# Three-product f16 sums in the first attention, shorter gate sums and a second load queue at the join, and another order in the second attention's turn

**Trace summary.** The page is one execution under the profiler, slowest core; times in us unless marked ns, Lnnn a source line. Parts: engine busy times, 40 slices in busy tenths (PEclk is TensorE's granted clock), DMA queues, the critical chain, the costliest instruction groups (busy, mean ns, idle before and its releaser), DMA issues. The chain is left out here.

```text
span 1713.8 us, 32687 instructions
## 1 busy us (share of the span) xinstructions
PE 1625.4 (95%) x12636; PEld 518.1 (30%) x12636; DVE 1224.6 (71%) x2620; ACT 1074.3 (63%) x1325; POOL 764.4 (45%) x467
## 2 busy tenths in 40 slices
PE   7899999999999999999599999999999999999996
PEld 3232333323232333322244432222222222222232
DVE  6767666675757666671467566889889898888965
ACT  2344544545454545444355546999999899998984
POOL 4578788878788788889324223000300030000012
PEclk8899999999999999999799985999999999999998
DMA  5100000000000000000201460111211122111000
GB/s 118 32 14 14 8 14 14 7 20 8 14 13 14 7 11 17 8 20 7 34 4 47 110 144 2 25 25 25 44 25 25 25 52 37 29 25 25 2 2 25
DMA packets 76509, 46.88 MB, mean 27 GB/s; under 512 B 22270, under 2 KB 75202, under 8 KB 76354
## 3 DMA queue, kind: packets, MB, share of 16 engines
q1 hardware_dynamic: 75010, 43.55, 12.2%
q10 hardware_dynamic: 1344, 1.25, 0.2%
HBM read 25.66 MB, written 9.31 MB: 20 GB/s over the span
## 5 line engine op out<-in xcount | busy, mean ns | idle before, releaser
L1770 ACT ACTIVATE probs<-ps_e 128x1024 f32<-128x1024 f32 x512 | 522.6, 1025 | 61.4 <-PE ps_e L1870 43.5
L369 POOL TENSOR_TENSOR acc<-acc,probs 128x1024 f32<-128x1024 f32 (+3 forms) x256 | 503.5, 1967 | 76.6 <-ACT probs L422 55.0
L422 ACT ACTIVATE probs<-ps_e 128x1024 f32<-128x1024 f32 (+1 forms) x320 | 285.9, 902 | 371.0 <-PE ps_e L591 125.1
L2009 DVE TENSOR_REDUCE maxpart<-ps_r 128x1 f32<-128x512 f32 x722 | 454.2, 683 | 47.0 <-PE ps_r L1842 47.0
L1880 PE MATMUL ps_o<-probs,v 128*9 128x256 f32 (+1 forms) x3952 | 314.3, 390 | 1.3 <-ACT probs L1770 1.3
L608 PE MATMUL ps_o<-probs,v 128*64 128x512 f32 (+3 forms) x1280 | 309.6, 563 | 0.2 <-ACT pv_raw L429 0.2
L1870 PE MATMUL ps_e<-qrows,krows 62*128 62x512 bf16 x1024 | 298.5, 385 | 1.4 <-DMA qrows<-maxrow 1.0
L1842 PE MATMUL ps_r<-krows,qrows 60*128 60x512 bf16 x873 | 289.8, 394 | 2.5 <-DVE maxpart L2009 1.5
L698 DVE TENSOR_REDUCE maxpart<-ps_x 128x2 f32<-128x1024 f32 x192 | 234.5, 1222 | 75.0 <-PE ps_x L516 75.0
L1703 POOL TENSOR_SCALAR nrows<-krows 60x4096 bf16<-60x4096 bf16 x3 | 31.6, 10549 | 323.5 <-DMA krows<-k_rows 323.4
L701 DVE CUSTOM_DVE_ANT_0 masked<-ps_x,later 128x128 f32<-128x128 f32 (+3 forms) x256 | 115.0, 486 | 60.7 <-PE ps_x L516 59.6
(11 more groups left out here) (325 smaller groups left out, 1703.2 us busy)
## 6 DMA issues: line engine op xcount, KB each, us to landing
qrows<-q_rows SPq DMA_DIRECT2D x64, 192.0 KB
rbc<-rden SPq DMA_DIRECT2D x128, 64.0 KB, 2.1
q_rows<-parts_q SPq DMA_DIRECT2D x24, 128.0 KB, 2.4
k_rows<-parts_k SPq DMA_DIRECT2D x24, 128.0 KB, 2.4
krows<-k_rows SPq DMA_DIRECT2D x16, 192.0 KB, 5.0
w_rows<-parts_w SPq DMA_DIRECT2D x6, 256.0 KB, 2.6
qrows<-a_rows SPq DMA_DIRECT2D x64, 24.0 KB
qrows<-w_rows SPq DMA_DIRECT2D x64, 24.0 KB
```

The costliest lines, as they stand in the source:

```text
L369: pool.tensor_tensor(acc[:, u % 2, :, o:], acc[:, u % 2, :, o:], probs[:, turn % RING, :, o:], ALU.add)\
L422: act.activation(probs[:, turn % RING, :, o:], ps_e[:, turn % 2, :, o:], ACT.Exp, scale=1.0 / math.sqrt(D0))\
L1770: act.activation(probs[:, HG * (turn % 2) + hh], ps_e[:, e % 2], ACT.Exp).then_inc(s_ex, 1)
L2009: dve.reduce_max(maxpart[:, at:at + 1], ps_r[:, k, :], AX.X).then_inc(s_bf[k], 1)
```

**Timings so far.**

| what | value |
|---|---|
| median time | 1714.67 us |
| profiled execution, its own time | 1715.76 us |
| its span | 1713.8 us |
| PE busy | 1625.4 us (95%) |
| DVE busy | 1224.6 us (71%) |
| ACT busy | 1074.3 us (63%) |
| POOL busy | 764.4 us (45%) |
| last nine adds of GpSimd in the first attention, from 798.40 us, one after the other | 19.05 us |
| one turn of the second attention, first value product to first value product, 1200.23 to 1204.91 us | 4.68 us |

**Computes.**

```python
x = _layernorm(x + _L0_attn_ref(x, ...))   # causal, 16 heads of 64, f32
x = _layernorm(x + _L0_ffn_ref(x, ...))    # 128 -> 512 -> 512 -> 512 -> 128
x = _layernorm(x + _L1_attn_ref(x, ...))   # 16 heads of 8, Gaussian bias from gates
x = _layernorm(x + _L1_ffn_ref(x, ...))    # 128 -> 128, low-rank delta

# _L0_attn_ref, of which the change touches v and the last line
v = jnp.einsum('bpm,hmd->bphd', x, V_w) + V_b
attn = jnp.einsum('bhqk,bkhd->bqhd', scores, v)
return jnp.einsum('bqhd,hdm->bqm', attn, O_w) + O_b

# _L1_attn_ref
c = _split_heads(jnp.tanh(mixed_q @ wfq + bfq + (glo @ wfg + bfg)))
p = jnp.sum(c * up[None], axis=-1)
z = jnp.sum(c * uz[None], axis=-1)
P = jax.nn.sigmoid(p) * key_len
Z = jax.nn.sigmoid(z) * key_len
G = -(j[None, None, None, :] - P[..., None]) ** 2 * 2.0 / Z[..., None] ** 2
probs = jax.nn.softmax(jnp.einsum('bhqd,bhkd->bhqk', q, k) / jnp.sqrt(D) + G)
```

**Modification.** In the first attention the value products and the output products become three products of f16 parts in place of one in f32 (the first pair's values and the last output product stay f32). GpSimd splits `wv` and `wo` once at the start. The context is scaled by GpSimd, rounded to f16 by ScalarE two turns later and its low part made by GpSimd one turn after that; the output product is planned four turns later than before. FFN weights are split first and then transposed as f16 parts, eight transposes in place of four, with one copy by ScalarE in place of two. `masked` becomes bf16.

In the join the sums over a head's features are made from two placements of the stationary columns in place of eight, so 16 matmuls in place of 64; the rows in DRAM are laid out by query chunk; the last load is shared by the queues of SyncE and ScalarE; 15 filler products in place of 17, and 3 in place of 4 in front of the next stage; the bf16 identity is made earlier, by GpSimd.

In the second attention the order of the blocks in a turn is changed, the difference block stands in front of the first scores, the last two blocks in front of the last value products, and ScalarE takes the positive part before the turn's first exp.

```diff
                     if ys[-1][0] == "wt":
-                        SPLIT[turn + 2] = ys[-1][1]
+                        HIGH[turn - 4] = ys[-1][1]
+                        SPLIT[turn - 3] = ys[-1][1]
+                        NORMED.append(turn + 2)
                     if ys[-1][0] == "sum":
                         SCALED[turn + 4] = ys[-1][1]
-                        due.setdefault(turn + 5, []).insert(0, ("yo", ys[-1][1]))
+                        CAST[turn + 6] = ys[-1][1]
+                        LOW[turn + 7] = ys[-1][1]
+                        due.setdefault(turn + 9, []).insert(0, ("yo", ys[-1][1]))
...
+            pool.wait_ge(s_ldw["v"], 16)
+            pool.tensor_copy(wv_part[0][:, :, :], wv[:, 2:, :]).then_inc(s_hw, 1)
+            pool.wait_ge(s_hw, 3)
+            pool.tensor_tensor(wv_part[1][:, :, :], wv[:, 2:, :], wv_part[0][:, :, :], ALU.subtract).then_inc(s_ws, 1)
+            pool.wait_ge(s_ldw["o"], 48)
+            pool.tensor_copy(wo_part[0][:, :, :], wo[:, :, :]).then_inc(s_hw, 1)
+            pool.wait_ge(s_hw, 4)
+            pool.tensor_tensor(wo_part[1][:, :, :], wo[:, :, :], wo_part[0][:, :, :], ALU.subtract).then_inc(s_ws, 1)
+
+            def weight_split(g):
+                pool.wait_ge(s_fh, g + 1)
+                pool.tensor_tensor(raw_part[:, 1, :], weight_rows(g), raw_part[:, 0, :], ALU.subtract).then_inc(s_fl, 1)
...
+            def context_low(u):
+                pool.wait_ge(s_ch, u + 1)
+                pool.tensor_tensor(ctxn_part[:, u % 2, 1, :], ctxn[:, :], ctxn_part[:, u % 2, 0, :], ALU.subtract)\
+                    .then_inc(s_cl, 1)
...
+            def context_high(u):
+                act.wait_ge(s_cx, u + 1)
+                if u >= 2:
+                    act.wait_ge(s_yp, AT["yo", u - 2] + 1)
+                act.activation(ctxn_part[:, u % 2, 0, :], ctxn[:, :], ACT.Copy).then_inc(s_ch, 1)
...
                 for t in range(4):
-                    mm = pe.matmul(out[:, t * P:(t + 1) * P], xt[:, (4 * g + t) * P:(4 * g + t + 1) * P],
-                                   wv[:, 2 * p:2 * p + 2, :].rearrange("m h d -> m (h d)"), start=True, stop=True)
+                    tokens = slice(t * P, (t + 1) * P)
+                    if p == 0:
+                        mm = pe.matmul(out[:, tokens], xt[:, (4 * g + t) * P:(4 * g + t + 1) * P],
+                                       wv[:, 0:2, :].rearrange("m h d -> m (h d)"), start=True, stop=True)
+                        continue
+                    for m, (x_at, w_at) in enumerate(((0, 0), (0, 1), (1, 0))):
+                        w = wv_part[w_at][:, 2 * p - 2:2 * p, :].rearrange("m h d -> m (h d)")
+                        mm = pe.matmul(out[:, tokens], x_part[:, g, x_at, tokens], w, start=m == 0, stop=m == 2)
...
-                    pe.wait_ge(s_cx, i + 1)
-                    last = pe.matmul(ps_y[:, :], wo[:, i // NQ, :], ctxn[:, i % 2, :], start=True, stop=True)
+                    pe.wait_ge(s_cl, i + 1)
+                    if i == 0:
+                        pe.wait_ge(s_ws, 4)
+                    for m, (w_at, c_at) in enumerate(((0, 0), (0, 1), (1, 0))):
+                        last = pe.matmul(ps_y[:, :], wo_part[w_at][:, i // NQ, :], ctxn_part[:, i % 2, c_at, :],
+                                         start=m == 0, stop=m == 2)
...
             for m in (1, 0):
-                for j in range(NJ):
-                    if m == 1 and j % 2 == 0:
-                        pe.wait_ge(s_ca, j // 2 + 1)
+                for odd in range(2):
                     for t in range(4):
+                        if m == 1 and odd == 0:
+                            pe.wait_ge(s_ca, t + 1)
+                        j = 2 * t + odd
                         mm = pe.matmul(ps_g[m][32 * t:32 * t + 32, 0:JB],
-                                       slide[:, m, t, NJ - 1 - j:5 * NJ - 1 - j],
-                                       cgate[:, j * JB:(j + 1) * JB], start=j == 0, stop=j == NJ - 1,
+                                       slide[:, m, 1 - odd:1 - odd + 2 * H1],
+                                       cgate[:, j * JB:(j + 1) * JB], start=odd == 0, stop=odd == 1,
                                        skip_group_check=True)
                 mm.then_inc(s_pp, 1)
-            keep_busy(ps_t, 17)
+            keep_busy(ps_t, 15)
...
+            act.wait_ge(s_dg, 16 * GATE_STORES)
+            load_g(act, 0, (1,))
...
-            return [("max", first + n) for n in (0, 3, 2, 1, 4, 5, 6, 7) if first < NU * BU]
+            return [("max", first + n) for n in (0, 3, 5, 2, 7, 4, 1, 6) if first < NU * BU]
...
-                    turns.append([place(op) for op in ops[:2]] + [place(op, bank) for op in extra] + [place(op) for op in ops[2:]])
+                    turns.append([place(op) for op in ops[:3]] + [place(op, bank) for op in extra] + [place(op) for op in ops[3:]])
...
+                for op in TURNS[turn]:
+                    if op[0] == "max" and op[1] in DIFF:
+                        positive(op[1])
                 for hh in range(HG):
                     exps(HG * turn + hh)
-                    for op in TURNS[turn][2 * hh:2 * hh + 2]:
-                        if op[0] == "max" and op[1] in DIFF:
-                            positive(op[1])
...
             for turn, ops in enumerate(TURNS):
-                rest = list(ops)
+                special = [op for op in ops if op[0] != "max"]
+                blocks = [op for op in ops if op[0] == "max"]
+
+                def maxima(first, last):
+                    for op in blocks[first:last]:
+                        ring(op)
+
+                maxima(0, 1)
                 for hh in range(HG):
                     scores(turn, hh)
-                    for op in rest[:1]:
-                        ring(op)
+                    if hh < HG - 1:
+                        maxima(2 * hh + 1, 2 * hh + 2)
+                    else:
+                        maxima(2 * hh, 2 * hh + 2)
                     pv_part(turn - 1, hh)
-                    for op in rest[1:2]:
-                        ring(op)
-                    rest = rest[2:]
+                    if hh < HG - 2:
+                        maxima(2 * hh + 2, 2 * hh + 3)
+                    if hh == 0:
+                        for op in special:
+                            ring(op)
                     if turn >= (NU - 1) * TU and (turn % TU, hh) in PE_SLOT:
                         step(*PE_SLOT[turn % TU, hh])
```

More of the change, by code:

```diff
@@ L74, in build @@
         wo = sb("wo", [P, NPAIR, P])
+        wv_part = [sb(f"wv_{part}", [P, H0 - 2, D0], F16) for part in ("hi", "lo")]
+        wo_part = [sb(f"wo_{part}", [P, NPAIR, P], F16) for part in ("hi", "lo")]
         bq = sb("bq", [P, NPAIR])
@@ L91, in build @@
         pv_raw = sb("pv_raw", [P, 2, QC])
-        ctxn = sb("ctxn", [P, 2, QC])
+        ctxn = sb("ctxn", [P, QC])
+        ctxn_part = sb("ctxn_part", [P, 2, 2, QC], F16)
         ones2 = sb("ones2", [P, 2, 32])
@@ L96, in build @@
         later = sb("later", [P, QC])
-        masked = sb("masked", [P, 2, QC])
+        masked = sb("masked", [P, 2, QC], BF16)
         squares = sb("squares", [P, NH, P], BF16)
-        w_stage_t = sb("w_stage_t", [P, QC])
+        raw_part = sb("raw_part", [P, 2, QC], F16)
+        ident16 = sb("ident16", [P, P], F16)
         expo = sb("expo", [P, 2, 3])
@@ L120, in build @@
         s_fl = sem("s_fl")
+        s_id = sem("s_id")
         s_up = sem("s_up")
@@ L147, in build @@
         s_cx = sem("s_cx")
+        s_ch = sem("s_ch")
+        s_cl = sem("s_cl")
         TURNS = [(u, kt) for u in range(NU) for kt in range(4 * (u % NQ) + 4)]
@@ L172, in build, with weight_rows, weight_group @@
         BEND = [sum(4 * (w % NQ + 1) for w in range(u + 1)) for u in range(NU)]
-        def weight_group(g, part):
+        turned = ps_y[:, :].bitcast(F16).rearrange("p (a n) -> p a n", a=2)
+        def weight_rows(g):
+            name, o = FGROUPS[g]
+            return raw[name][:, :, :].rearrange("p o n -> p (o n)") if o is None else raw[name][:, o, :]
+        def weight_group(g):
             name, o = FGROUPS[g]
             if o is None:
-                return wt_part[name][:, part, 0, :], ps_y[:, :]
-            return wt_part[name][:, part, :, o * P:(o + 1) * P], ps_y[:, :].rearrange("p (i q) -> p i q", q=P)
+                return wt_part[name][:, :, 0, :], turned
+            return wt_part[name][:, :, :, o * P:(o + 1) * P], turned.rearrange("p a (i q) -> p a i q", q=P)
         def width(b):
@@ L233, in plan @@
             return before, turns, after
-        SCALED, SPLIT = {}, {}
+        SCALED, SPLIT, NORMED, HIGH = {}, {}, [], {}
+        CAST, LOW = {}, {}
         BEFORE, PLAN, AFTER = plan()
@@ new lines, in weight_split, with weight_norms @@
+            def weight_split(g):
+                pool.wait_ge(s_fh, g + 1)
+                pool.tensor_tensor(raw_part[:, 1, :], weight_rows(g), raw_part[:, 0, :], ALU.subtract).then_inc(s_fl, 1)
+            def weight_norms():
```

(96 more changed lines are left out.)

44 lines of the change are left out of this document (13 added, 31 removed).

**Forecast.** The prediction took TensorE to bound the kernel at both places, busy 1625.4 of 1713.8 us. First attention 8, join 1.5 and second attention 5.5 sum to 15 us less: 1699.5 us, range 1686 to 1711.

**Outcome.** New time over old: 0.9952, so close to no change.

The changed kernel takes 1707.22 us (median of six runs, 1704.86 to 1709.55) against 1714.74 us for six runs of the kernel before: a ratio of 0.9952, 95% interval 0.9942 to 0.9962, so 7.5 us less. The profiled execution has a span of 1705.6 us, 8.2 us less than before.

| stretch | before, us | after, us | difference |
|---|---|---|---|
| start to the first transpose of the FFN (first attention) | 828.65 | 821.91 | -6.74 |
| to the first gate sum (FFN, projections) | 155.84 | 156.72 | +0.88 |
| to the first maxima product of the second attention (join) | 26.37 | 28.27 | +1.90 |
| to its first value product | 50.15 | 50.33 | +0.18 |
| first to last value product | 629.85 | 625.40 | -4.45 |

The account below looks back on a forecast made before the run.

Parts of the forecast that it names:

- First attention: First attention as a whole: shorter f16 products, less GpSimd's added work at its end, net 8 us less.
- a group of values: First attention, value products: three short f16 passes may cost nearly what four did; 1 to 6 us less.
- an output product: First attention: three f16 products replacing one f32 output product give back 0.2 us each, 6 us for 28.
- the weight transposes: First attention: eleven groups of weight transposes, made as f16 parts, give back about 4 us.
- GpSimd at the end of that stage: End of first attention: GpSimd gets 31 more subtractions, three or four on its end; 4 to 5 us back.
- Join: Between FFN and second attention: fewer gate sums and split loads, against a possible clock loss; net 1 to 2 us less.
- The shorter gate sums: Join: gate sums fall from 64 to 16 products; of their 6.9 us about 0.6 is on the path.
- the split loads: Join: eight loads split over two queues, 1.3 us less.
- The loss of the clock: Join: TensorE idles some 4 us longer and may lose its clock earlier, taking part of the gain back.
- Second attention: Second attention: the turn stays at 4.68 us, the wait for the unit's maxima mostly goes; 5.5 us less in the sum.
- waits for the unit's maxima: Second attention: of 8.0 us, 5 to 6 expected to go; a later transfer of the maxima may cost 1.
- The case against the change: Both attentions: TensorE stalls 32 times 0.6 us, 128 turns each 0.1 us longer; 1723 us; slower given 0.05.

**Why the prediction was right in direction and half as large.**

The forecast was 1699.5 us, 15 us less than before; the kernel takes 1707.2, 7.5 less. The range of 1686 to 1711 holds it, and faster was rightly the likely side. **The main cause of the measured outcome:** f16 parts in place of f32 in the first attention take 18.4 us out of TensorE's queue, but only 6.7 us reach that stage's end, because VectorE's row maxima and then, in the last pair of heads, GpSimd's sums set the pace there. TensorE waits 10.0 us more for the maxima, and the last pair gives 4.7 us back. With a cut of half the columns in VectorE's maxima, made in both kernels, the same change brings 14.8 us (1697.4 to 1682.7 us) instead of 7.5, and 13.0 us in the first attention instead of 6.7. The second attention's new turn gives another 4.5 us, and the FFN and the join take 2.8 back.

- **First attention, forecast 8 us less, measured 6.7.** The net was near by luck, from terms that were wrong and cancelled; the forecast's own terms (11 to 16 us less, 4 to 5 back) have their middle at 9. The f16 products were mis-sized: a group of values saves 0.31 us (forecast 1 to 6 us in all, measured 8.7) and an output product 0.31 instead of 0.2 (forecast 6 us, measured 9.3); the weight transposes, forecast at 4 us, save 0.04 us a group, 0.4 us. The forecast took TensorE as the bound throughout. The step that was missing is that this holds only as long as VectorE frees the bank with the maxima products in time. Its waits for that rose from 15.5 to 25.5 us, and the 3.4 us of waits for the low parts of the keys went. That makes 11.8 us, and the changed kernel was 11.4 us ahead when the last pair's own part began; a pair of heads, 97.06 us before, got only 1.3 us shorter.
- **GpSimd at the end of that stage, forecast 4 to 5 us back, measured 4.7.** Right in size, in part for another reason. GpSimd took 78.8 us from the scaling of the last context before the last pair to the last row sum instead of 74.2. With the last pair's output products back in f32, so three subtractions fewer, that stretch is 73.3 us and the kernel takes 1701.8 us. The subtractions account for 3.5 of the 5.5 us between the two. The rest, from the trace, is a loop that the forecast did not have: TensorE waits 2.7 us for a low part that GpSimd makes late, is then granted half its clock for 10.2 us (768.0 to 778.2 us), the exps come late, and GpSimd, which is behind, stands idle for them for 3.7 us. With the products in f32 the clock stays at 1.00 there and the idle time is 0.4 us. Which share the wait has and which the clock was not tried.
- **Join, forecast 1.5 us less, measured 1.9 us more.** This step failed on its sign. The shorter gate sums were to give 0.6 us through VectorE and the split loads 1.3. VectorE's chain did start its next step 0.7 us earlier and the two queues did shorten the issue of the loads by 1.1 us (2.69 to 1.55), yet the next stage began 0.1 us later (22.88 us after the first gate sum instead of 22.77). The stores of the gate rows, all on SyncE's queue, were as late as VectorE already: before, their last pair was issued at 1000.89 us, back to back with the others, VectorE's last step having ended at 1000.84. In the changed kernel two pairs of them took 1.5 us to issue instead of 0.9 and 1.1, so the queue ended 1.0 us later after the first gate sum, 1.7 later relative to the arithmetic. The load on the DMA engines does not explain it (share 0.93 from 990 to 995 us, and 1.02 in the same place before); the slow issue stands in all six profiles with the new layout of the rows in DRAM (1.4 to 1.7 us) and in neither of the two with the old one (0.9 to 1.1), but the layout was not tried alone. The loss of the clock, which the forecast named but gave too little, cost the other 1.8 us: TensorE idled 6.8 us instead of 0.9 (forecast some 4 longer), was granted 0.51, the lower of its two levels (1.2 GHz), when the next stage began, and three fillers took 5.4 us where four took 3.6 at full clock. With seven more fillers in the gap the clock stayed at 1.00, the first maxima product came 2.74 us after the stage's start instead of 5.39, and the first value product 2.9 us earlier. That gain of 2.9 us is more than the 1.9 that the join had lost. The Trainium skill, "DMA: Bandwidth & Descriptors", section "Issuing engines are not separate DMA queues", says that starting transfers from several engines saves only the issue time. The trace agrees: 1.1 us of issue were saved, and the time from the last store's issue to the first load was not shorter (2.11 us before, 2.31 after).
- **FFN, no change forecast, 0.9 us more.** TensorE runs at half clock for the first 14.4 us of the stage instead of 12.4. The stage's length goes with that time and not with the code: 155.8 us with 12.2 and 12.4 us at half clock (the changed kernel with the last pair's output products in f32, and the kernel before), 156.7 to 156.8 with 14.4 to 14.8 us in the six other profiles, one of them the kernel before with the cut in VectorE's maxima. Why the low clock lasts longer there stays open.
- **Second attention, forecast 5.5 us less, measured 4.5.** The turn stayed at 4.68 us, as forecast. Of the 8.0 us of waits for the unit's maxima 6.8 went, more than forecast, but a unit fell only from 39.78 to 39.53 us, 3.5 us in 14 units; the first unit gave another 1.0. The step that failed is to count a wait removed as time won. The two transposes of a unit were also moved between a block of products for the maxima and the scores that run beside it on the other half of the rows, so the pair ran one after the other. With the transposes straight behind the value products, the step with the finished contexts fell from 1.99 to 1.68 us, a unit to 39.17, and the kernel takes 1703.3 us, although TensorE then waits 6.6 us for the maxima again. With the old turn in the changed kernel the stretch of the value products went back from 625.4 to 629.1 us (629.9 before the change) and the kernel takes 1709.9, so the turn and not the new layout of the rows gave most of this part.
- **The case against the change** was stalls of 0.6 us in each of 32 units, from ScalarE's wait for the context and GpSimd's late adds, and 0.1 us more in each of 128 turns, 1723 us in all. Its two terms make 32 us, which would be about 1731 on top of the forecast. TensorE waited for the context's low part in three places only, 5.1 us in all, and the turn did not become longer; the stalls that did grow were those for VectorE's maxima, which that argument did not name.

**What to carry to other kernels.**

Price a shorter product by the distance from its first start to the start of what follows, and then look for the engine that will set the pace once TensorE is 2% faster: a small wait in the table (15.5 us here) is the sign of it, and cutting that engine's work in both kernels shows how much of the gain it holds. When fillers keep TensorE's clock up through a gap, count them again after every change that moves the gap's start, and look at the granted clock behind every new wait, as the low clock can outlast the wait (10.2 us after one of 2.7 us here); and when an operation is moved to end a wait, check what ran side by side at its new place.

**What the runs showed of the hardware.**

- TensorE's clock in a gap: after 6.8 us without a matmul it was granted 0.51 and three f32 products of 512 columns took 5.4 us; after 0.5 us without one it was granted 1.00 and they took 2.7 us. In the last pair of heads it waited 2.7 us and was granted 0.50 from 768.0 to 778.2 us, where like products of 512 columns are 0.42 us apart instead of 0.21; after another wait in that pair, of 2.1 us (799.30 us), it kept 1.00.
- Two bf16 products of 512 columns on different halves of the rows start together (1218.96 us, both) and cost 0.23 us as a pair. Each change between such products, full-height products and value products with four column tiles costs, by an estimate, about 0.1 us more: like products follow each other after 0.22 us, but the difference block holds its place in the turn for 0.32 to 0.33 us. The Trainium skill, "TensorEngine Tiling (Array Packing)", section "Key Properties", says that a change of the tiling mode drains TensorE. The trace agrees, with about 0.1 us for each.
- Twelve f16 products of 128 columns take 0.78 us, 65 ns each, weight loads included; four f32 products of the same size take 1.09 us, 0.27 us each. Eight f16 transposes (0.55 us) were hardly shorter than four in f32 (0.59).
- The same first attention ended at 821.9, 822.1, 823.3 and 823.5 us in the profiles of four kernels that share its code: differences of a microsecond between whole times say little, those of a stage's own stretch say more.
